# Table remainders subtracted in the middle of a pair's one-hot parts, from SBUF instead of PSUM

### What is the reference?

```python
e = jnp.stack([tbl_0[ids[:, 0]], ..., tbl_25[ids[:, 25]]], axis=1)      # (2048, 26, 128)
sd = jnp.einsum('bfd,bd->bf', e, dense)
ss = jnp.einsum('bfd,bgd->bfg', e, e)
pairs = ss[:, iu, ju]                                # f < g
z = jnp.concatenate([dense, sd, pairs], axis=1)
h = jnp.concatenate([z, dense], axis=1)
h = jnp.maximum(h @ W_top1 + b_top1, 0.0)
h = jnp.maximum(h @ W_top2 + b_top2, 0.0)
y = h @ W_top3
```

### What was edited?

The subtractions of a pair move from behind its four one-hot parts to between the second and the third. They read the upper part from `table_hi` in SBUF, and ScalarE's copies of it to PSUM go, with their waits. `psG` and `psM` become two tensors each. VectorE clears `psG` at the start, and the first products wait for that instead of for the remainders.

```diff
-        two_psG = pb("psG", [P, 2, 512])
-        two_psM = pb("psM", [P, 2, 2, CHUNK])
...
+        psG = [pb(f"psG{i}", [P, 512]) for i in range(2)]
+        psM = [pb(f"psM{i}", [P, 2, CHUNK]) for i in range(2)]
...
                 copy(table_hi[:, i, :], staged[i % STAGES][0:KP, :]).then_inc(hi_ready, 1)
-                act.wait_ge(hi_ready, i + 1)
-                if i >= 2:
-
-                    act.wait_ge(lo_ready, i - 1)
-                copy(upper_parts[i % 2][0:KP, :], table_hi[:, i, :].bitcast(fp32)).then_inc(upper_ready, 1)
...
-                dve.wait_ge(upper_ready, i + 1)
-                dve.tensor_tensor(table_lo[:, i, :], staged[i % STAGES][0:KP, :], upper_parts[i % 2][0:KP, :],
+                dve.wait_ge(hi_ready, i + 1)
+                dve.tensor_tensor(table_lo[:, i, :], staged[i % STAGES][0:KP, :], table_hi[:, i, :].bitcast(fp32),
                                   ALU.subtract).then_inc(lo_ready, 1)
...
+            for i in range(2):
+                clear = dve.memset(psG[i][:, :], 0.0)
+            clear.then_inc(products_clear, 1)
             dve.wait_ge(constants_ready, 2)
             for pair in range(NPAIRS):
-                onehots(0, pair, range(0, RING))
+
+                onehots(0, pair, range(0, CS // 2))
                 for i in range(2 * pair, min(2 * pair + 2, SMALL)):
                     split(i)
-                onehots(0, pair, range(RING, CS))
+                onehots(0, pair, range(CS // 2, CS))
...
-                            pe.wait_ge(lo_ready, SMALL)
+                            pe.wait_ge(products_clear, 1)
```

More of the change, by code:

```diff
@@ L178, in dlrm_tower @@
         hi_ready = sem("hi_ready")
-        upper_ready = sem("upper_ready")
+        products_clear = sem("products_clear")
         lo_ready = sem("lo_ready")
```

### What does the profiler show before the change?

The page is one execution under the profiler, slowest core; times in us unless marked ns, Lnnn a source line. Parts: engine busy times, 40 slices in busy tenths (PEclk is TensorE's granted clock), DMA queues, the critical chain, the costliest instruction groups (busy, mean ns, idle before and its releaser), DMA issues.

```text
span 387.6 us, 14163 instructions
## 1 busy us (share of the span) xinstructions
PE 339.3 (88%) x6056; PEld 306.1 (79%) x6056; DVE 194.2 (50%) x589; ACT 193.7 (50%) x235; POOL 259.6 (67%) x280
## 2 busy tenths in 40 slices
PE   0456689799899998999899999999999999898767
PEld 0456678799788887989788998889888999787656
DVE  1678689559811785248713873196416852002000
ACT  1687425476614664366615664456355554534211
POOL 6777777777777777777777777777777777730000
PEclk9988699899989999999999999999999999999888
DMA  5999857445672258525542456245533552242120
GB/s 136 241 229 244 175 127 170 98 101 140 127 130 69 75 134 137 112 69 143 137 119 71 114 146 138 71 102 145 137 76 80 130 125 64 65 87 50 29 39 2
DMA packets 58562, 44.43 MB, mean 115 GB/s; under 512 B 37123, under 2 KB 52419, under 8 KB 58504
## 3 DMA queue, kind: packets, MB, share of 16 engines
q1 hardware_dynamic: 48172, 25.46, 31.3%
q0 software_dynamic: 8704, 17.84, 17.4%
q10 hardware_dynamic: 1628, 0.26, 0.4%
HBM read 37.78 MB, written 5.76 MB: 112 GB/s over the span
## 4 chain that ended last, share of the span: by engine, by line
PE 61%; DMA 17%; SPq 9%; issue 5%; ACT 4%; DVE 2%; ACTq 1%; POOL 1%
PE psL L649 26%; PE psM L730 10%; PE psG L700 8%; DMA pairs<-products 7%; DMA products<-gram 7%; PE psM L737 6%; PE psT L672 5%; SPq L226 4%; SPq L241 4%; PE psM L726 4%; DMA rows<-in_tbl,index 2%; ACT vec L452 2%; PE psM L742 1%; ACT gram L452 1%; DVE onehot L598 1%
## 5 line engine op out<-in xcount | busy, mean ns | idle before, releaser
L275 POOL DMA_INDIRECT rows<-in_tbl,index x272 | 258.5, 950 | 83.6 <-issue 79.5
L598 DVE TENSOR_SCALAR onehot<-wanted,row_of 125x256 fp32r<-125x256 int32 x576 | 180.8, 384 | 136.8 <-PE psL L649 128.0
L649 PE MATMUL psL<-onehot,table_hi 125*128 125x256 f32 x576 | 154.2, 303 | 12.7 <-issue 7.1
L649 PE MATMUL psL<-onehot,table_lo 125*128 125x256 f32 x576 | 146.5, 290 | 0.0
L649 PEld LDWEIGHTS psL<-onehot,table_hi 125*128 125x128 f32 x576 | 114.6, 199 | 15.6 <-issue 7.4
L649 PEld LDWEIGHTS psL<-onehot,table_lo 125*128 125x128 f32 x576 | 114.6, 199 | 0.4 <-issue 0.4
L452 ACT ACTIVATE vec<-psT 128x512 f32<-128x512 f32 (+1 forms) x78 | 87.7, 1124 | 41.2 <-PE psT L672 41.1
L452 ACT ACTIVATE vec<-psL 128x512 f32<-128x512 f32 (+1 forms) x40 | 44.4, 1109 | 46.9 <-PE psL L649 45.2
L700 PEld LDWEIGHTS psG<-vec 128*27 128x27 f32 x4096 | 46.0, 104 | 23.3 <-issue 18.2
L700 PE MATMUL psG<-vec 128*27 128x26 f32 x4096 | 55.1, 192 | 7.4 <-issue 5.6
L672 PE MATMUL psT<-ident,rows 128*128 128x128 f32 x288 | 45.2, 274 | 15.0 <-DMA rows<-in_tbl,index 15.0
(11 more groups left out here) (28 smaller groups left out, 74.9 us busy)
## 6 DMA issues: line engine op xcount, KB each, us to landing
wanted<-in_small_ids SPq DMA_DIRECT2D x32, 256.0 KB, 6.6
rows<-in_tbl,index POOLq DMA_INDIRECT x272, 2.5
products<-gram SPq DMA_DIRECT2D x24, 175.5 KB
vec<-in_tbl SPq DMA_DIRECT2D x6, 448.0 KB
pairs<-products SPq DMA_DIRECT2D x18, 104.0 KB
products<-gram SPq DMA_DIRECT2D x14, 87.8 KB
rows<-in_r_dense_features SPq DMA_DIRECT2D x16, 64.0 KB
wanted<-in_small_ids SPq DMA_DIRECT2D x8, 128.0 KB
```

The source lines that it names most:

```text
L275: pool.indirect_dma_start(out=rows[q][:, v * D:(v + 1) * D], out_offset=None, in_=tables[GATHERED[v]], in_offset=bass.IndirectOffsetOnAxis ...
L598: last = dve.tensor_scalar(onehot[:, c % RING, k, f, :], wanted[0:KP, slot, f, :], row_of[0:KP, o:o + 1], None, ALU.is_equal)
L649: last = pe.matmul(psL[bank][:, f * CHUNK:(f + 1) * CHUNK], part[:, 2 * pair + f, o * D:(o + 1) * D], onehot[:, c % RING, k, f, :], start= ...
```

### How fast was the old version?

| what | value |
|---|---|
| median of three timed runs | 385.4 us |
| the profiled execution: own time, span | 389.39 us, 387.6 us |
| PE busy | 339.3 us (88%) |
| POOL busy | 259.6 us (67%), 272 gathers with 0.30 us between them |
| DVE, ACT busy | 194.2 us, 193.7 us (50% each) |
| look-ups of pairs 1 to 4 of the first chunk start (chain of waits) | 25.69, 35.20, 44.47, 52.85 us |

### Did it help?

Run time went up by 0.68%.

The changed kernel takes 389.34 us (median of 20 runs, 386.14 to 394.56), the kernel before 386.44 us (20 runs, 383.18 to 389.42). The ratio is 1.0068 with a 95% interval of 1.0039 to 1.0097: slower by about 2.6 us. The two profiled executions must not be set against each other as times: that of before took 389.39 us, about 3 us above its median, and that of after 386.14 us, the shortest of its 20.

The account below looks back on a forecast made before the run. The prediction took VectorE to bound the first chunk and GpSimd's gathers the rest: last landing about 354 us plus 30 us gives 384 us of span for 387.6, about 1.5 us off 385.4. It forecast 384.0 us, 378.5 to 387.0.

Parts of the forecast that it names:

- Look-ups of the first chunk start earlier, about 9.5 us at the loop: First chunk: subtractions go under the previous look-up's second half, so the steady loop starts about 9.5 us sooner.
- The gain meets the gathers: Steady loop: the 9.5 us gained at the start run into GpSimd's 272 gathers, issued without pause until 342.8 us.
- TensorE can move up at most 11 us: Last gather: its rows land at 346.3 us, its transposes come at 357.5, so TensorE gains at most 11 us.
- Should gathers not be held up, the gain is about 7 us: Whole kernel: the gain forecast if the SBUF subtractions delay no gathers, about 7 us.
- Subtractions from SBUF hold gathers up, 7.6 us in all: First chunk: nine SBUF subtractions of 1.2 us each delay GpSimd by a share of 0.7, 7.6 us together.
- The case against: First chunk: every subtraction blocks GpSimd for its whole 1.2 us, 10.9 us in all; time about 387 us.
- The last landing at 354 us and 30 us from there: End of the kernel: last rows land at about 354 us, 30 us remain: 384 us of span for 387.6.
- the stated 387.0: Whole kernel: upper end of the forecast range, 378.5 to 387.0 us around 384.0.

### Why was the prediction wrong?

The main cause: the changed kernel moves GpSimd's unbroken row of 272 gathers about 3 us back, since its subtractions read two operands from SBUF while gathers are issued, and TensorE, whose first chunk ends 9.6 us sooner, has no distance left to the gathered rows, so the delay reaches the end. With the new order but the subtractions from PSUM the last gather started at 342.4 us and the time was 0.9976 of before; with the whole change it started at 345.4 us and the time was 1.0068 of before: 3.0 us and 3.6 us. With four more gathers, and still PSUM, it started at 348.0 us and the time was 1.0105; with four gathers taken out of the changed kernel, which keeps its SBUF operands, 341.5 us and 0.9941.

- *Look-ups of the first chunk start earlier, about 9.5 us at the loop.* Right: they started at 22.57, 29.89, 37.27 and 42.26 us where 23, 31, 38 and 43 were forecast, and the loop's first transposes moved from 57.15 to 47.59 us.
- *The gain meets the gathers.* Right in kind: in the changed kernel's trace TensorE waited 9.4 us for gathered rows in the loop, where it had not before; it waited 5.0 us less for products from DRAM.
- *TensorE can move up at most 11 us, by the last transposes at 357.5 us and the last landing at 346.3.* This step failed: the distance was taken at the last group of rows, and it is smaller elsewhere. In the same trace the smallest that its landings show is 4.5 us, at 308.77 us. The second smallest is at the first group of the last chunk: TensorE came at 314.05 us, and the rows, issued at 305.04 us, landed at 308.19 by the trace; with the 4.30 us that the changed kernel shows at this place they would have landed at about 309.3 (an estimate). That is 4.7 to 5.9 us of slack, in a profiled execution that was itself 3 us above the median. In the trace of the new order alone TensorE came within 0.6 us of its rows four times from 184 us on, and waited for them at 309.46 us. The place is not fixed: in five traces of the new order with single subtractions the last gather that TensorE had to wait for began between 182 and 308 us, always for the first rows of a chunk. The rows there landed 4.3 to 9.4 us after the gather's start, where the prediction counted 3.4; of that, 0.94 was added wrongly, as the 2.5 us to landing already run from the start of the gather.
- *Should gathers not be held up, the gain is about 7 us.* Refuted: with the new order alone no gather was held up, the first chunk ended 8 us sooner, and the kernel gained 0.24%, 0.9 us (interval from 0.7% faster to 0.2% slower).
- *Subtractions from SBUF hold gathers up, 7.6 us in all.* Right in kind, too large: 2.6 us in the profiled execution, 4.2 in another (last gather at 345.4 and 347.0 us against 342.8). The one case seen before, 0.48 us under 0.69 us of an operation on two SBUF operands (an addition, not a subtraction as the prediction has it), was carried over to nine; but only a gather whose start falls under a subtraction waits. With each subtraction made twice the last gather still started at 345.3 us. The case against, 10.9 us of hold-up, was further off still, though its 387 us is nearer to the time.
- *The last landing at 354 us and 30 us from there, 384 us of span, and so 1.5 us off the median.* The two errors had opposite signs, the hold-up too large and the slack too large, and the slack weighed more. In the changed kernel's trace the last rows landed at 348.0 us, and the end came 36 us later, since TensorE was not waiting for them. That its span of 384.3 us meets the sum's 384 is luck: it belongs to the shortest of 20 runs. With the new order alone 0.9 us is all that the slack left by the medians, and the delay of 3 to 4 us comes on top of it: 2 to 3 us of loss (an estimate) where 1.5 us of gain was forecast. Measured was a loss of 2.6 us, and 389.34 us lies above the stated 387.0. The 20 runs beside it put the kernel before at 386.44 and not at 385.4 us. That the time stays within 1% was given 0.68, and it did.

On the hold-up there is a page to read beside the trace: the Trainium skill, "SBUF — State Buffer", section "SBUF: two separate sides", says that a VectorE operation with two SBUF inputs contends with a GpSimd operation that reads SBUF, and that whichever starts first takes the shared ports for the whole instruction while the other is blocked. The trace agrees in one direction: the gather of 28.65 us, with a subtraction under way until 29.8, took 1.96 us for 0.94. It differs in the other: a pair of subtractions that began at 20.06 us, under a gather running from 19.52 to 20.46, took 2.45 us, and in a second trace of the kernel, in the same position, 2.35 us, where other pairs of that kernel took 2.40 to 2.52 us; so the gather had held them up by 0.1 us at most.

What stays open: with the first chunk left long, the delay of the gathers costs less regularly. The old order with SBUF sources measured 1.012 of before, the doubled subtractions from SBUF 0.9998, with last gathers at 346.4 and 345.3 us. Why the rows that TensorE waits for land so late after their gathers isn't shown, nor where the new order alone loses most of its 8 us: in its trace TensorE waited only 0.56 us for rows in the loop. And how much of the 9.6 us comes through with the gathers out of the way was not settled: with a quarter of most groups' gathers left out, the medians lay 5.5 us apart, in few and scattered runs.

### What carries over to other kernels?

An engine that is only 67% busy can set the pace: if it works through one long queue without a wait of its own, look for the place where its consumer's slack is smallest, which need not be the last one, and take the landing times from that place, before counting a gain elsewhere. Here a gain of 8 us on the consumer's side was worth 0.9 us. When such a queue is made of gathers issued by GpSimd, a VectorE operation on two SBUF operands beside it is not free even where VectorE has time: with one operand in PSUM, in the same order, no gather lasted over 1.10 us.

### What did the runs show that was not expected?

- A gather is held up only if it starts under a subtraction, and not right at its beginning. In the changed kernel subtractions began at 27.39, 34.65 and 40.89 us, 0.01 to 0.02 us ahead of gathers of 0.94 us that were not lengthened; the one of 13.43 us, 0.06 us ahead of a gather, held it for 1.04 us.
- Gathers and one-hot comparisons keep step: four comparisons of 0.314 us last as long as one gather with its pause, 1.25 us. So it would depend on how the two engines happen to lie at the start which gathers collide (argued, not tested); two traces of the same program had the last gather at 345.4 and 347.0 us.
- Gathers land unevenly: over the eight gathers of a trace for which the profile gives it, the median from start to landing is 2.5 us before and 2.7 us in the kernel with doubled subtractions from SBUF, but the longest there is 9.0 us, and at the place that set the end of the changed kernel the chain gives 4.30 us.
